# A graph network kernel: the lo comparison moved ahead of the near work, two small copies moved from VectorE to ScalarE

### What is the reference?

```python
def _L0_gnn_ref(x, edge_index, edge_attr, W1, b1, W2, b2, root, bias, gamma, beta):   # phase l0
    h = relu(edge_attr @ W1 + b1)
    w_edge = (h @ W2 + b2).reshape(-1, ind, out_dim)
    aggr = segment_sum(einsum('ei,eio->eo', x[src], w_edge), dst)
    out = aggr + x @ root + bias            # then a normalisation over the nodes, and relu

def _L1_gnn_ref(node_features, edge_attr, ...):                                       # phase l1
    m = einsum('ei,ej,ijh->eh', node_features[col], edge_attr, W_msg_tp) * norm_msg_tp
    m = silu(m) @ W_msg_lin * norm_lin
    agg = segment_sum(m, row)               # then a gated update of the nodes

def rgcn_conv(x, src, dst, edge_type, W, root, bias):                                 # phases l2a, l2b
    msg = sum over r of where(edge_type == r, x[src] @ W[r], 0)
    cnt = zeros((num_nodes, NUM_RELATIONS)).at[dst, edge_type].add(1.0)
    norm = 1.0 / maximum(cnt[dst, edge_type], 1.0)
    agg = segment_sum(msg * norm[:, None], dst)
    return agg + x @ root + bias

def _L3_gnn_ref(features, src, dst):                                                  # phase l3
    x = features * (clip(out_deg, 1) ** -0.5)[:, None]
    agg = zeros_like(features).at[dst].add(x[src])
    return agg * (clip(in_deg, 1) ** -0.5)[:, None]

h = maximum(layernorm(x), 0)                # ahead of each layer
x = x + layer(h)
```

### What does the change do?

`is_lo` of the next chunk is compared right after a chunk's own work, ahead of `near_finish`, in all four phases with near rows. The copy of the mask bytes (`near_bits_now`, now two buffers) goes to ScalarE as a byte copy, issued up to three chunks ahead. In l3 the picked rows stay in PSUM and ScalarE places them into `gathered2` between its distances; TensorE waits for that placing, and issues the near rows of l3 behind the chunk's whole sum, not behind its sixth tile.

```diff
@@ -10,6 +10,7 @@
 BF16 = mybir.dt.bfloat16
 F16 = mybir.dt.float16
 I32 = mybir.dt.int32
+I8 = mybir.dt.int8
 
 
 N_NODES, F, RELATIONS = 3125, 16, 8
@@ -169,7 +170,7 @@
         near_key_rows = sb("near_key_rows", [CHUNKS, KEYS * EP], F16)
         near_key = sb("near_key", [NEAR_NP, 2, NEARS * EP], F16)
         near_bits = sb("near_bits", [EP, CHUNKS, KEYS], I32)
-        near_bits_now = sb("near_bits_now", [EP, NEARS], I32)
+        near_bits_now = sb("near_bits_now", [EP, 2, NEARS], I32)
         bit_of_byte = sb("bit_of_byte", [EP, 3], I32)
         node_key_int = sb("node_key_int", [NEAR_NP, 2], I32)
         node_key = sb("node_key", [NEAR_NP, 2])
@@ -747,7 +748,7 @@
                 pe.wait_ge(near_hot, chunks_before(ph) + chunk + 1)
                 if ph == "l3" and later(chunk, 1):
 
-                    pe.wait_ge(near_picked, chunks_before(ph) + chunk)
+                    pe.wait_ge(ev("l3_near_placed"), chunk)
                 parts_of, f = (node_parts1[0:NEAR_NP], ROW1) if ph == "l1" else (node_parts[:], F)
                 for t in range(NEAR_OF[ph]):
                     for g, (first, end) in enumerate(((0, NEAR_LO), (NEAR_LO, BLOCK))):
@@ -791,9 +792,11 @@
                     if ph != "l3" and follows(chunk, 2):
                         near_turn(ph, chunk + 2)
                     add_chunk(ph, chunk, s, range(4, 6))
-                    if follows(chunk, 3):
+                    if ph != "l3" and follows(chunk, 3):
                         near_rows(ph, chunk + 3)
                     add_chunk(ph, chunk, s, range(6, T), last=not follows(chunk, 1))
+                    if ph == "l3" and follows(chunk, 3):
+                        near_rows(ph, chunk + 3)
                     if ph != "l3" and follows(chunk, 2):
                         near_messages(ph, chunk + 2, s)
                 near_chunks(pe, body)
@@ -976,21 +979,45 @@
                     act.wait_ge(near_done, chunks_before(ph) + chunk)
                 act.copy(near_outerT[:, 0:NEAR_OF[ph] * EP], bank[TURNED_BANK][:, 0:NEAR_OF[ph] * EP]).then_inc(near_copied, 1)
 
+            def near_bits_of(ph, chunk, s):
+
+                if later(chunk, 2) or ph != "l1":
+
+                    act.wait_ge(near_picked, chunks_before(ph) + chunk - 1)
+                bits = near_bits[:, bass.ds(chunk, 1), keys_of(ph)].rearrange("p c k -> p (c k)")
+                act.copy(near_bits_now[:, s, 0:NEAR_OF[ph]].bitcast(I8), bits.bitcast(I8)).then_inc(near_bits_in, 1)
+
+            def near_place(chunk, s):
+
+                act.wait_ge(near_picked, chunks_before("l3") + chunk + 1)
+                act.copy(gathered2[:, s, far("l3"):T, :], near_rows_ps["l3"][:, :, 0, :]).then_inc(ev("l3_near_placed"), 1)
+
             def masks_and_near(ph):
-                if ph != "l3":
-                    near_copy(ph, 0)
-                    near_copy(ph, 1)
+                def near_result(chunk, s):
+                    if ph == "l3":
+                        near_place(chunk, s)
+                    else:
+                        near_copy(ph, chunk)
+
+                near_bits_of(ph, 0, 0)
+                near_bits_of(ph, 1, 1)
+                near_result(0, 0)
+                near_bits_of(ph, 2, 0)
+                near_result(1, 1)
 
                 def body(chunk, pair, s):
                     masks(ph, chunk, s)
-                    hi_distances(ph, chunk, pair, s, end=ph != "l1")
-                    if ph != "l3" and later(chunk, 1) and follows(chunk, 1):
-                        near_copy(ph, chunk + 1)
+                    hi_distances(ph, chunk, pair, s, end=ph == "l2a" or ph == "l2b")
+                    if later(chunk, 1) and follows(chunk, 1):
+                        near_result(chunk + 1, 1 - s)
                     if ph == "l1":
 
                         silus(chunk, s)
+                    if ph == "l1" or ph == "l3":
                         hi_distances(ph, chunk, pair, s, begin=False)
                     hi_one_hots(ph, chunk, s, later(chunk, 2))
+                    if follows(chunk, 3):
+                        near_bits_of(ph, chunk + 3, 1 - s)
                 near_chunks(act, body)
 
             def preload(column, function):
@@ -999,6 +1026,7 @@
 
 
             act.wait_ge(ev("spare_set"), 1)
+            act.wait_ge(ev("near_bits_made"), 1)
             preload(1, ACT.Silu)
             masks_and_near("l1")
             act.wait_ge(ev("l1_lin"), 1)
@@ -1286,12 +1314,7 @@
                 count, before_this = NEAR_OF[ph], chunks_before(ph) + chunk
                 rows = near_rows_ps[ph]
                 width = ROW1 if ph == "l1" else F
-                bits = near_bits_now[:].bitcast(mybir.dt.int8).rearrange("p (k b) -> p k b", b=4)
-                if later(chunk, 1) or ph != "l1":
-
-                    dve.wait_ge(near_picked, before_this)
-                dve.tensor_copy(near_bits_now[:, 0:count], near_bits[:, bass.ds(chunk, 1), keys_of(ph)].rearrange("p c k -> p (c k)")
-                                ).then_inc(near_bits_in, 1)
+                bits = near_bits_now[:, s, :].bitcast(I8).rearrange("p (k b) -> p k b", b=4)
 
                 def where(bit, into, source):
                     n = into.shape[2]
@@ -1314,18 +1337,13 @@
                 halve(1).then_inc(near_halved, 1)
                 fill(1)
                 halve(2).then_inc(near_halved, 1)
-                if ph == "l3":
-                    placed = gathered2[:, s, far("l3"):T, :][:, :, None, :]
-                    dve.wait_ge(near_halved, HALVINGS * before_this + 3)
-                    dve.tensor_copy(placed, rows[:, :, 0:1, :]).then_inc(ev("l3_near_placed"), 1)
-                    dve.wait_ge(ev("l3_near_placed"), chunk + 1)
-                    dve.sem_inc(near_begun, 1)
-                    where(0, placed, rows[:, :, 1:2, :]).then_inc(near_picked, 1)
-                    return
-                near_types(ph, chunk)
+                if ph != "l3":
+                    near_types(ph, chunk)
                 dve.wait_ge(near_halved, HALVINGS * before_this + 3)
                 dve.sem_inc(near_begun, 1)
                 where(0, rows[:, :, 0:1, :], rows[:, :, 1:2, :]).then_inc(near_picked, 1)
+                if ph == "l3":
+                    return
                 dve.wait_ge(near_picked, before_this + 1)
                 if later(chunk, 1) or ph != "l1":
 
@@ -1348,12 +1366,20 @@
                     dve.wait_ge(near_counted, 3 * chunk + 3)
                     dve.reciprocal(edge_norm[:, bass.ds(chunk * T + far("l1"), NEAR1)], near_count[:])
 
+            def begin_chunk(ph, chunk, pair, s):
+
+                dve.wait_ge(fields_in[s], fields_in_by(ph, pair))
+                Steps(ph, chunk, s).mark(matches(is_lo[:, s], count_lo, s, SRC_LO if ph == "l1" else DST_LO, LO))
+
             def with_near(ph, chunk_body):
+                begin_chunk(ph, 0, 0, 0)
                 for chunk in range(2):
                     near_finish(ph, chunk, 0, chunk)
 
                 def body(chunk, pair, s):
                     chunk_body(chunk, pair, s)
+                    if follows(chunk, 1):
+                        begin_chunk(ph, chunk + 1, pair + s, 1 - s)
                     if follows(chunk, 2):
                         near_finish(ph, chunk + 2, pair + 1, s, follows(chunk, 3))
                 near_chunks(dve, body)
@@ -1405,9 +1431,7 @@
 
             def l1(chunk, pair, s):
                 st = Steps("l1", chunk, s)
-                dve.wait_ge(fields_in[s], fields_in_by("l1", pair))
                 slot_free("l1", chunk)
-                st.mark(matches(is_lo[:, s], count_lo, s, SRC_LO, LO))
                 dve.wait_ge(S["l1"]["rows_in"][s], 16 * far("l1") * (pair + 1))
                 dve.wait_ge(ea8_in[s], 16 * (pair + 1))
                 dve.tensor_tensor(product1[:, 0:far("l1")].rearrange("p t (j h) -> p t j h", h=F),
@@ -1477,9 +1501,7 @@
 
                 def l2(chunk, pair, s):
                     st = Steps(ph, chunk, s)
-                    dve.wait_ge(fields_in[s], fields_in_by(ph, pair))
                     slot_free(ph, chunk)
-                    st.mark(matches(is_lo[:, s], count_lo, s, DST_LO, LO))
                     one_hots(ph, s, (0,))
                     n = far(ph)
                     dve.wait_ge(near_done, chunks_before(ph) + chunk + 1)
@@ -1517,12 +1539,10 @@
 
             def l3(chunk, pair, s):
                 st = Steps("l3", chunk, s)
-                dve.wait_ge(fields_in[s], fields_in_by("l3", pair))
                 slot_free("l3", chunk)
-                st.mark(matches(is_lo[:, s], count_lo, s, DST_LO, LO))
                 one_hots("l3", s, (0, 1))
                 dve.wait_ge(S["l3"]["rows_in"][s], 16 * far("l3") * (pair + 1))
-                dve.wait_ge(near_picked, chunks_before("l3") + chunk + 1)
+                dve.wait_ge(ev("l3_near_placed"), chunk + 1)
                 split(st, gathered2[:, s], lambda k: one_hots("l3", s, ((2, 3), (4, 5), (6, 7), ())[k]))
```

### What did one profiled run look like?

How to read it: one execution, slowest core, us unless ns; L and a number is a source line. 1 busy time by engine, 2 the same in 40 slices (tenths; PEclk the granted TensorE clock), 3 DMA queues, 4 the chain that set the end, 5 groups by cost and what they waited for, 6 DMA issues and landing times. The chain is left out here.

```text
span 4783.0 us, 106225 instructions
## 1 busy us (share of the span) xinstructions
PE 4461.7 (93%) x29576; PEld 3064.6 (64%) x29576; DVE 4385.7 (92%) x12465; ACT 3144.2 (66%) x4959; POOL 3406.5 (71%) x2615
## 2 busy tenths in 40 slices
PE   5999999999988999999979999998999997888887
PEld 3777777777754444444437777776777775566665
DVE  5999999999988999999969999997999997999997
ACT  4777777777755666666636666665666665666665
POOL 4888888888847888888836666665666664767675
PEclk9999999999999999999989999999999998999999
DMA  2111111111112222222211111111111111111111
GB/s 68 20 18 18 18 18 18 18 18 18 18 20 64 55 56 56 56 56 57 56 35 27 27 27 27 27 25 39 26 27 26 27 27 23 28 27 28 27 28 21
DMA packets 344557, 152.04 MB, mean 32 GB/s; under 512 B 268540, under 2 KB 329032, under 8 KB 344392
## 3 DMA queue, kind: packets, MB, share of 16 engines
q0 software_dynamic: 112000, 66.23, 10.8%
q1 hardware_dynamic: 232517, 85.33, 7.3%
HBM read 138.72 MB, written 9.77 MB: 31 GB/s over the span
## 5 line engine op out<-in xcount | busy, mean ns | idle before, releaser
L598 PE MATMUL acc<-one_hot,stationary 125*128 125x392 bf16 x12000 | 2361.6, 330 | 153.2 <-ACT one_hot L877 144.6
L582 POOL DMA_INDIRECT gathered<-table_l,row_numbers x1200 | 1587.2, 1323 | 550.0 <-issue 320.8
L598 PEld LDWEIGHTS acc<-one_hot,stationary 125*128 125x128 bf16 x12000 | 1092.4, 98 | 867.0 <-issue 193.6
L864 ACT ACTIVATE distances<-count_hi,fields 125x392 bf16<-125x392 f16 (+1 forms) x2500 | 1212.7, 557 | 0.0
L849 ACT CAST mask<-is_lo 125x1024 bf16<-125x1024 f32 x500 | 521.7, 1043 | 861.4 <-DVE is_lo L1161 542.0
L582 POOL DMA_INDIRECT fields_all<-table_l,row_numbers x600 | 789.9, 1316 | 238.5 <-issue 152.7
L1208 DVE TENSOR_TENSOR stationary<-mask,parts 125x1024 bf16<-125x1024 bf16 x1500 | 943.4, 682 | 0.2 <-issue 0.2
L582 POOL DMA_INDIRECT gathered<-table_l2a,row_numbers x400 | 511.8, 1280 | 302.3 <-DVE parts L1190 136.1
L691 PE MATMUL bank<-w,h1T 128*125 128x256 f32 x3200 | 715.7, 382 | 10.0 <-DVE product L1225 8.3
L1180 DVE TENSOR_SCALAR one_hot<-count_hi,fields 125x392 bf16<-125x392 f16 x2300 | 721.1, 338 | 0.0
L755 PE MATMUL rows_ps<-node_parts,h1T 125*125 125x192 bf16 (+1 forms) x7200 | 674.1, 251 | 26.4 <-DVE node_parts L1259 19.3
(11 more groups left out here) (213 smaller groups left out, 4291.7 us busy)
## 6 DMA issues: line engine op xcount, KB each, us to landing
near_key<-near_keys_by_chunk SPq DMA_DIRECT2D x300, 122.1 KB
gathered<-table_l,row_numbers POOLq DMA_INDIRECT x1200
fields<-edge_fields SPq DMA_DIRECT2D x500, 31.2 KB
fields_all<-table_l,row_numbers POOLq DMA_INDIRECT x600
gathered<-table_l2a,row_numbers POOLq DMA_INDIRECT x400
gathered<-table_l2b,row_numbers POOLq DMA_INDIRECT x400
ea<-in_edge_attr SPq DMA_DIRECT2D x100, 62.5 KB
near_key<-near_keys_by_chunk SPq DMA_DIRECT2D x100, 61.0 KB
```

The costliest lines, as they stand in the source:

```text
L582: pool.indirect_dma_start(out=gathered[ph][:, s, t, :], in_=table[ph], out_offset=None, in_offset=bass.IndirectOffsetOnAxis(ap=row_numbers ...
L598: mm = pe.matmul(acc[:, :], stationary[:, s, k, t, :, :].rearrange("p a b -> p (a b)"), one_hot[:, s, t, :], start=first and t == 0 and k ...
L864: ins = act.activation(distances[:, i * n:(i + 1) * n], count_hi[:, 0:n], ACT.Abs, scale=-1.0, bias=fields[:, s, k, t:t + 1].bitcast(F32))
```

### How long did it take before?

| | before |
|---|---|
| time, median of 3 | 4784.44 us (4783.63 to 4788.35) |
| the profiled execution's own time | 4784.77 us |
| its span | 4783.0 us |
| TensorE busy, matmuls | 4461.7 us (93%) |
| VectorE busy | 4385.7 us (92%) |
| ScalarE busy | 3144.2 us (66%) |
| GpSimd busy | 3406.5 us (71%) |
| `near_bits_now` copy in l3, VectorE | 534 ns each, 83 in 600 us |
| granted TensorE clock | 0.984 of full speed |

### What did the forecast say?

VectorE and ScalarE's late one-hots were taken to bound l3, TensorE with small VectorE waits l2a and l2b, gathers l1. The sum was 4784 - 80 - 26 = 4678 us, range 4640 to 4722.

### Did it help?

Change in run time: -2.8%.

| | before | after |
|---|---|---|
| time, median of 4 each, on the same chip | 4786.4 us | 4652.07 us (4650.29 to 4656.31) |
| ratio after/before | | 0.9721, 95% interval 0.9707 to 0.9736 |
| span of the profiled execution | 4783.0 us | 4654.4 us |
| GpSimd busy | 3406.5 us (71%) | 3395.2 us (73%) |
| VectorE busy | 4385.7 us | 4185.4 us |

What follows compares the result with a forecast made beforehand.

Steps and rivals of the forecast that it cites:

- l3, forecast 80 us: Last phase: VectorE falls from 7.2 to about 6.2 us a chunk; chunk taken as 6.4, saving 0.8 us x 100.
- the next limits: In l3, after VectorE's load falls: TensorE's 6.2 us of work a chunk, and four GpSimd gathers costing up to 6.5 us.
- l2a and l2b, forecast 26 us: In both phases, VectorE's shorter chunk removes TensorE's small recurring wait before the transposes, estimated at 0.13 us x 200.
- l1, forecast nothing: In l1, gathers are issued back to back, 898 of 900 us, so six gathers set the chunk and nothing is gained.
- The other side: In l3, near rows behind the whole sum wait for placing; 1 us a chunk net loss, about 4800 us; slower 0.02.

### Why was the prediction right, and where it was not?

The kernel took 4652.07 us, where 4678 was forecast with a range of 4640 to 4722. The time lies in the range, but one phase that was forecast to give nothing gave 23.8 us.

**The main cause.** 78 of the spans' 128.6 us come from l3, whose chunk fell from 7.20 to 6.41 us, because VectorE's load was lowered and the comparison that starts ScalarE was taken out from behind the near work, together. VectorE, busy for 278.61 of 300 us, had next to nothing to spare: with the comparison early alone TensorE merely exchanged its wait for the one-hots for one for VectorE's operands (0.95 us a chunk), and l3 took 708.8 instead of 713.0 us. With the mask bytes on ScalarE alone l3 took 669.7 us, 6.76 a chunk: VectorE was busy for 262.55 of 300 us, and by the timelines a loop over two chunks set the pace, from the late comparison over the one-hots, the sum, the near rows and the halvings to the comparison two chunks on. With both it took 646.1 us, and with the placing on ScalarE and the near rows behind the whole sum too 635.0.

**l3, forecast 80 us, measured 78.** The forecast had VectorE's chunk shortened by 0.67 us for the mask bytes and 0.37 us for the placing, and the next limits between 6.2 and 6.5 us, of which it took 6.4. The kernel after runs at 6.41, between these limits, and its gathers, 400 us for 251 or 1.59 us each, are back to back at 6.37 for four. The busy times from 4150 to 4550 us in the kernel after, for TensorE's matmuls, its weight loads, VectorE, ScalarE and GpSimd, then the granted clock:

```profile
4150.00:4550.00 400.00, 384.86 (x3002) 277.20 (x3001) 359.27 (x1122) 309.08 (x499) 320.79 (x251) 1.00 0.19 31
```

320.79 us of spans and 251 gaps of 0.30 us are 396 of the 400 us, but TensorE is busy for 384.86 of them, 6.17 us a chunk, which is the 6.2 us of work that the forecast gave it. Which of the two holds l3 now stays open: no run made the gathers fewer in l3, and back-to-back gathers were not the limit in l1 (below). What the forecast lacked is how the parts depend on each other. The 0.37 us of the placing is worth 11 us, not 37: with the two other edits in place l3 is at 6.53 already. And with the comparison put back behind the near work, everything else as after, the kernel took 4744.23 us and l3 711.0: the placing on ScalarE with the near rows behind the whole sum, which helps with an early comparison, costs 41 us with a late one. By the timelines the near rows' place lengthens the two-chunk loop by 1.0 us; no run moved it alone. The early comparison opens that loop, since it no longer waits for the halvings.

**l2a and l2b, forecast 26 us, measured 25.7.** The forecast read from the transposes' start right behind VectorE's outer product that VectorE cost TensorE a little over a tenth of a microsecond in each chunk. The direction is shown: the mask bytes on ScalarE alone take 28.2 us off both phases, and the idle time of TensorE's weight loads ahead of the transposes fell from 21.5 to 7.7 us between 3400 and 3900 us. The size, 0.13 us a chunk, was an estimate that no row gave, and that it came so close is partly luck. After the change VectorE waits for the near rows; in the waits from 3400 to 3900 us the kernel before has no line like this one:

```profile
DVE rows_ps L1322 <- PE rows_ps L756: 25.3, 66, 0.4
```

VectorE now waits for TensorE, which is busy for all of the 500 us by its modelled ends. The comparison early alone gives 16.3 us here, so the gains don't add; why they don't was not tried.

**l1, forecast nothing, measured 23.8 us.** This is the step that failed, and it is most of the 26 us between the forecast 4678 and the measured 4652. It said: gathers are issued back to back (898 of 900 us), so six gathers set the chunk. They were back to back, but with the mask bytes on ScalarE and the comparison late they did not set it: with one gather in six left out, l1 took 950.1 us against 952.2 with six. In the kernel before itself this was not tried. GpSimd then waited for VectorE instead. The waits of the kernel with five gathers, 1600 to 2300 us:

```profile
ACT lo_bf L851 <- DVE is_lo L1191: 214.5, 64, 3.6
...
POOL fields_all L583 <- DVE parts L1229: 170.4, 73, 2.7
```

A gather's span was taken as fixed, and it is not: between before and after, two of VectorE's operations and the gathers became shorter together. In l1 from 1600 to 2300 us, before and after, by the groups of VectorE:

```profile
L1273 DVE TENSOR_SCALAR h1T<-near_key,node_key 125x250 bf16<-125x250 f16 x143 | 60.6, 424 | 0.0
L1299 DVE COPY_PREDICATED rows_ps<-near_bits_now,rows_ps 125x192 f32<-125x192 int8 x72 | 42.7, 593 | 0.0
```

```profile
L1301 DVE TENSOR_SCALAR h1T<-near_key,node_key 125x250 bf16<-125x250 f16 x148 | 41.7, 281 | 0.0
...
L1322 DVE COPY_PREDICATED rows_ps<-near_bits_now,rows_ps 125x192 f32<-125x192 int8 x74 | 26.9, 363 | 0.0
```

The near one-hot fell from 424 to 281 ns and the second halving from 593 to 363 ns, on unchanged shapes, while the gather fell from 1.317 to 1.277 us (1500 to 2400 us). The Trainium skill, in "GPSIMD Engine Reference", section Specifications, says that GpSimd's SBUF interfaces are shared with VectorE and contend with VectorE instructions in a two-port performance mode or with two SBUF inputs. The trace agrees in that spans of both engines shorten together between before and after, and no run here took either engine's work away whole to see the other. With one gather in six left out they did not move together: the other gathers fell from 1.294 to 1.217 us, while VectorE's near one-hot rose from 332 to 478 ns and its third halving from 302 to 593 ns. So VectorE's longer spans may have taken up part of what the missing gather would have given.

Of the 23.8 us, the mask bytes alone give 11.1 and the comparison alone 8.5, and both together 19.5. The other 4.3 us come with an edit that touches only l3, and no run shows where they come from; l2a and l2b together differ by up to 9.1 us between kernels in which they hold the same work. What sets l1's chunk in the kernel after, where the gathers are still issued nearly back to back (722.82 + 566 x 0.30 = 893 of 900 us), was not tried and stays open.

**The other side.** The forecast's way to a slower kernel was a round of waits in l3, because the near rows come behind the whole sum and wait for the placing. As the forecast words it, 1 us a chunk more than is saved would be 100 us, 4884 and not about 4800; its figure follows if a round costs 1 us against the 0.8 saved. The mechanism exists where the comparison stays late, at 0.42 us a chunk (41 us against the mask bytes alone), less than half of that round. It does not arise in the change, where the waits ahead of TensorE's matmuls in l3 are 15.1 us in 400.

### What carries over to other kernels?

When several engines work on chunks in turn, write down both what each engine must do in a chunk and every loop that comes back to the same instruction one or two chunks later; a change to one of them is worth only the distance to the next. Here three edits gave 4, 43 and 2 us in the last phase one at a time and 78 together, and two of them without the third gave 2: judge such edits together before one is thrown away for doing nothing. Back-to-back issue on an engine is no proof that it is the limit: with one gather in six left out of l1 the phase changed by 2.1 us, and the spans of the other gathers and of VectorE's operations beside them changed.

### What did the runs show of the hardware that was not expected?

The same copy of four int32 per partition on VectorE took between 170 and 544 ns in l3, 534 on average, so most of its span was not the copying. In l1, with two int32, the median was 155 ns. On ScalarE the bytes take 179 to 208 ns.

In the kernel with the comparison late and the placing first, the wait ahead of each second sum is 1.7 to 2.1 us, and the granted clock of stretches of 100 us in its l3 is 0.95 to 0.98, where it is 0.99 to 1.00 in the kernel that differs there only by the placing coming later:

```profile
4302.48 5.82 PE L599 MATMUL acc<-one_hot,stationary 125*128 125x392 bf16 x24 [2.03 <-ACT one_hot L880]
...
4318.46 4.14 PE L599 MATMUL acc<-one_hot,stationary 125*128 125x392 bf16 x24 [2.07 <-ACT one_hot L880]
```

The first 24 matmuls took 5.82 us instead of 4.14, behind an idle time of 2.03 us; from 4302.50 to 4306.40 us the granted clock was 0.59 on average, so most of that stretch ran at 1.2 GHz. The idle time alone does not decide it: behind 2.07 us the sum at 4318.46 took 4.14 us, at a granted clock of 1.00. Ten sums of the phase are slow like this. At up to 1.68 us each they can make up most of the difference between its mean chunk of 7.24 us and the 7.04 us each of a pair of chunks without a slow sum, an estimate.
